# Projection bias added on GpSimd, and a context laid out by channel, in a decoder layer of attention, RWKV mixing and experts

### What does this kernel compute?

```python
# latent attention, 16 heads, latent width 72
Wdkv   = ln(x) @ latent_w + latent_b                     # [b, s, 72]
q      = einsum('btc,hcl->bhtl', ln(x), Wd_w) + Wd_b
attn   = softmax(mask(einsum('bhtl,bsl->bhts', q, Wdkv) / 4))
z      = einsum('bhts,bsl->bhtl', attn, Wdkv)            # -> [b, t, 16*72]
x      = x + z @ out_w + out_b
# two-directional RWKV of the context (k = v = ctx), gated by x
ek     = exp(ctx)
Af, Bf = scan over t of (ew*A + ek*ctx, ew*B + ek);  Ab, Bb the same backwards
cur    = exp(u + ctx)
x      = x + sigmoid(ln(x)) * (Af + Ab + cur*ctx) / (Bf + Bb + cur)
# 8 experts, two chosen for each token
x      = x + sum over chosen e of w_e * (silu(h @ gate_e) * (h @ up_e)) @ down_e,  h = ln(x)
```

### What was edited?

The output bias is loaded into all 128 partitions (`obb`). POOL adds it to `X` in eight pieces of two sequences, each after the first layer norm of its group has read `X`; VectorE's addition of the projection waits for that too. The two bias matmuls of each sequence go, and their rows with them. The context is laid out on the host as [channel of 128, half, sequence, token], so that a load brings channels onto partitions; the transposes on TensorE go, ScalarE's exponential and VectorE's product read the loaded tile `CX`, and the next load waits for the product (`s_evv`) where it waited for the transposes. A scan step no longer takes a turn on `TR2`.

```diff
     def stage_a(g):
         yield from own(a_norm(g), "norm")
         yield from a_kv(g)
+        yield from a_bias(g)
+
+    def a_bias(g):
+        for i in (2 * g, 2 * g + 1):
+            emit("xb", i)
+            yield from rest(5)
...
         while len(ctx_in) <= g:
             yield -1
-        yield from tr2_turn()
         emit("w1", g, k)
         if k == 1 and g + 1 < NG:
             emit("ctx", g + 1)
             ctx_in.append(g + 1)
-        tr2_used()
         yield 0.6
...
-    beside = [[(0, first()), (0, stage_a(1)), (0, own(ln1_stats(2), "norm")), (0, own(ln1_stats(3), "norm")), (19, stage_a(2)), (35, stage_a(3))],
+    beside = [[(0, first()), (0, stage_a(1)), (5, a_bias(0)), (0, own(ln1_stats(2), "norm")), (0, own(ln1_stats(3), "norm")), (19, stage_a(2)), (35, stage_a(3))],
...
-        CX = cxa[:, 0:1024].rearrange("p (b c) -> p b c", b=GB)
+        CX = cxa[:, 0:1024].rearrange("p (k b t) -> p k b t", k=2, b=GB)
...
-            if name in ("w1", "wb"):
+            if name == "wb":
                 tr2_free[s] = last2
...
-            elif name == "w1":
-                last2 = (s_evv, nth(*s))
...
             def load_ctx(g):
                 if g:
-                    sp.wait_ge(s_w1, nth("w1", g - 1, 1))
-                e.dma_start(CX, cv[:, GB * g:GB * (g + 1), :]).then_inc(s_ctx, 16)
+                    sp.wait_ge(s_evv, nth("w1", g - 1, 1))
+                e.dma_start(CX, ctxin[:, :, GB * g:GB * (g + 1), :]).then_inc(s_ctx, 16)
...
             def project(b, i):
...
-                    for a in range(2):
-                        e.matmul(o, onr[:, :], obr[:, a, :], start=a == 0, stop=False)
                 for m in range(*PARTS_O[i]):
-                    p = e.matmul(o, zP[b // NB % 2][:, m, 128 * (b % NB):128 * (b % NB) + 128], Ow[:, m, :], start=False, stop=m == NQ - 1)
+                    p = e.matmul(o, zP[b // NB % 2][:, m, 128 * (b % NB):128 * (b % NB) + 128], Ow[:, m, :], start=m == 0, stop=m == NQ - 1)
...
-            def transpose_ctx(g, k):
-                pe.wait_ge(s_ctx, 16 * (g + 1))
-                tr2_wait("w1", g, k)
-                for b in range(GB):
-                    p = e.transpose(TR2[:, 128 * b:128 * b + 128], CX[:, b, 128 * k:128 * k + 128], ident[:, :])
-                p.then_inc(s_w1, 1)
...
-                             (obf[0:1, :], ob.rearrange("(a c) -> a c", a=1))):
+                             (obb, ob.rearrange("(a c) -> a c", a=1).broadcast_to([128, C]))):
...
             def ctx_exp(g, k):
                 n = nth("w1", g, k)
-                ac.wait_ge(s_w1, n)
+                ac.wait_ge(s_ctx, 16 * (g + 1))
...
-                e.activation(epv, trv, ACT.Exp).then_inc(s_wexp, 1)
+                e.activation(epv, CX[:, k], ACT.Exp).then_inc(s_wexp, 1)
...
             def add_x1(i):
                 v = X[:, 2 * i:2 * i + 2, :].rearrange("p b c -> p (b c)")
                 ve_.wait_ge(s_O, 8 * (i + 1))
+                ve_.wait_ge(s_xb, i + 1)
                 e.tensor_tensor(v, PO[:, 0, :], v, ALU.add).then_inc(s_add, 1)
...
-                e.tensor_tensor(evv, trv, epv, ALU.mult).then_inc(s_evv, 1)
+                e.tensor_tensor(evv, CX[:, k], epv, ALU.mult).then_inc(s_evv, 1)
...
+            def add_bias(i):
+
+                xb = X[:, 2 * i:2 * i + 2, :]
+                po.wait_ge(s_xn, 2 * nth("xn", 1, i // 2, 0, 2))
+                po.wait_ge(s_small, N_SMALL)
+                e.tensor_tensor(xb, xb, obb.unsqueeze(1).broadcast_to([128, 2, C]), ALU.add).then_inc(s_xb, 1)
```

More of the change, by code:

```diff
@@ L620, in build @@
         Lw = sb("Lw", [128, 2, 2, L], f32r, s1)
-        obr = sb("obr", [1, 2, C], f32r, s1)
-        onr = sb("onr", [1, 128], f32r, s1)
         s1.close()
@@ L667, in build @@
         ios = piece(32).rearrange("p (b e) -> p b e", e=NE)
-        obf = piece(256)
+        obb = piece(256)
         RUN = piece(NE)
@@ L684, in build @@
         xv = x.rearrange("b t c -> t b c")
-        cv = ctxin.rearrange("b t c -> t b c")
         ov = out.rearrange("b t c -> t b c")
@@ L726, in build @@
         s_zh = [[sem(f"z_packed_half{i}{j}") for j in range(2)] for i in range(2)]
-        s_O, s_add = sem("projected"), sem("x1_added")
-        s_w1, s_wexp, s_evv, s_wcu, s_wcw = sem("ctx_transposed"), sem("ek"), sem("ekv"), sem("cur_k"), sem("cur_kv")
+        s_O, s_xb, s_add = sem("projected"), sem("x_biased"), sem("x1_added")
+        s_wexp, s_evv, s_wcu, s_wcw = sem("ek"), sem("ekv"), sem("cur_k"), sem("cur_kv")
         s_scan, s_wsum, s_wrcp, s_wb, s_wk = sem("scans"), sem("wkv_sums"), sem("wkv_rcp"), sem("wkv_transposed"), sem("wkv_ready")
@@ L751, in build @@
         IDX = len(POOLC) + NG + 2
-        ACTC = {n: i + 1 for i, n in enumerate(("lw", "identr", "mask", "ut", "onem", "onr", "wd", "ob", "ew", "eu"))}
-        DVEC = {n: i + 1 for i, n in enumerate(("lw", "wd", "ob", "wdb", "wdbh", "ios", "ecap", "jio", "run"))}
+        ACTC = {n: i + 1 for i, n in enumerate(("lw", "identr", "mask", "ut", "onem", "wd", "ew", "eu"))}
+        DVEC = {n: i + 1 for i, n in enumerate(("lw", "wd", "wdb", "wdbh", "ios", "ecap", "jio", "run"))}
         N_SMALL = 7 * 16
@@ L1023, in project @@
                     pe.wait_ge(s_ow, 16)
-                    pe.wait_ge(s_cdve, DVEC["ob"])
                     pe.wait_ge(s_add, b // 2)
@@ L1133, in tensor_program @@
                     project(*a)
-                elif name == "w1":
-                    transpose_ctx(*a)
                 elif name == "wb":
@@ L1165, in scalar_program @@
             e.activation(onem[:, :], XN[:, 0, 0:128], ACT.Copy).then_inc(s_cact, 1)
-            e.activation(onr[:, :], XN[0:1, 0, 0:128], ACT.Copy).then_inc(s_cact, 1)
             ac.wait_ge(s_wd, 16)
@@ L1171, in constants @@
                 ac.wait_ge(s_small, N_SMALL)
-                e.activation(obr[:, 0, :], obf[0:1, :], ACT.Copy).then_inc(s_cact, 1)
                 e.activation(ew, xws, ACT.Exp).then_inc(s_cact, 1)
@@ L1185, in normalise @@
                 else:
-                    ac.wait_ge(s_cact, ACTC["onr"])
+                    ac.wait_ge(s_cact, ACTC["onem"])
                 for b in (q, q + 1):
@@ L1387, in constants @@
             def constants():
-                ve_.wait_ge(s_cact, ACTC["ob"])
                 ve_.wait_ge(s_small, N_SMALL)
-                sub_lo(obr[:, 1, :], obf[0:1, :], obr[:, 0, :]).then_inc(s_cdve, 1)
                 e.tensor_scalar(wdb_s, wdb_s, 0.25, None, ALU.mult).then_inc(s_cdve, 1)
@@ L1892, in gpsimd_program @@
                     probs(*a)
+                elif name == "xb":
+                    add_bias(*a)
                 elif name == "w6":
@@ L1942, in _lay @@
     a = {
-        "x": g["x"], "ctxin": g["ctx_1024"],
+        "x": g["x"], "ctxin": g["ctx_1024"].transpose(2, 0, 1).reshape(2, 128, B, T).transpose(1, 0, 2, 3),
         "lw": g["L0_attn_latent_w"].reshape(2, 128, L).transpose(1, 0, 2),
```

### Where does the old version spend its time?

The page is one execution under the profiler, slowest core; times in us unless marked ns, Lnnn a source line. Parts: engine busy times, 40 slices in busy tenths (PEclk is TensorE's granted clock), DMA queues, the critical chain, the costliest instruction groups (busy, mean ns, idle before and its releaser), DMA issues.

```text
span 662.0 us, 11266 instructions
## 1 busy us (share of the span) xinstructions
PE 563.6 (85%) x3778; PEld 492.2 (74%) x3778; DVE 421.4 (64%) x889; ACT 367.3 (55%) x997; POOL 329.7 (50%) x305
## 2 busy tenths in 40 slices
PE   1997869998979998999769768788689999999991
PEld 0885657776768876778556547787689999999991
DVE  4468575565876739856653766768257777777760
ACT  4376535755658544645453335356357767767651
POOL 3374736515254276632631462245557777676533
PEclk9999989999999997999997987779689999999997
DMA  6234453553445322523321158436678887888710
GB/s 218 98 55 68 60 71 64 67 85 56 64 83 98 53 42 54 103 70 60 49 62 51 27 170 264 135 74 132 178 190 222 230 223 217 230 231 217 183 34 0
DMA packets 55422, 75.92 MB, mean 115 GB/s; under 512 B 11394, under 2 KB 44804, under 8 KB 55108
## 3 DMA queue, kind: packets, MB, share of 16 engines
q1 hardware_dynamic: 44234, 63.32, 39.2%
q0 software_dynamic: 10384, 11.86, 9.4%
q10 hardware_dynamic: 746, 0.02, 0.1%
HBM read 48.90 MB, written 10.40 MB: 90 GB/s over the span
## 4 chain that ended last, share of the span: by engine, by line
PE 45%; DVE 15%; issue 12%; POOL 12%; ACT 7%; DMA 6%; POOLq 1%; SPq 0%; another core or an unknown queue 0%; ACTq 0%; DVEq 0%
PE P L922 20%; PE PO L922 9%; PE PO L1035 4%; POOL xs L1839 4%; PE P L1000 3%; PE P L1018 3%; ACT EB L1227 3%; POOL EB L1803 3%; DVE small L1467 2%; DVE ZT L1482 2%; DVE arena L1504 2%; DVE arena L1506 1%; PE P L1080 1%; DMA qT<-qP 1%; DMA out<-Y,TK 1%
## 5 line engine op out<-in xcount | busy, mean ns | idle before, releaser
L922 PE MATMUL P<-GT,WF 128*128 128x256 f32 x1104 | 150.3, 296 | 7.0 <-DVE GT L1377 2.7
L1227 ACT ACTIVATE EB<-P,small 128x128 f32<-128x128 f32 x256 | 90.4, 365 | 115.0 <-DVE small L1467 109.3
L1803 POOL TENSOR_TENSOR EB<-EB,small 128x512 f32<-128x512 f32 x64 | 76.0, 1189 | 156.7 <-DVE small L1471 156.6
L922 PEld LDWEIGHTS P<-GT,WF 128*128 128x128 f32 x1104 | 143.9, 203 | 7.9 <-issue 4.9
L1880 POOL DMA_INDIRECT out<-Y,TK x46 | 74.7, 1624 | 74.3 <-ACT Y L1316 57.5
L1018 PE MATMUL P<-PT,V 128*72 128x512 f32 x128 | 69.4, 625 | 21.7 <-DVE ZT L1482 18.2
L1853 POOL DMA_INDIRECT cxa<-xd,TK x46 | 61.5, 1337 | 39.2 <-DMA TK<-xs 29.1
L1000 PEld LDWEIGHTS P<-KT,qT 72*128 72x128 f32 x512 | 68.4, 195 | 9.7 <-DMA qT<-qP 6.4
L1035 PE MATMUL PO<-Ow,zP 128*128 128x256 f32 x288 | 75.2, 402 | 0.0
L1000 PE MATMUL P<-KT,qT 72*128 72x128 f32 x512 | 69.5, 279 | 5.1 <-DMA qT<-qP 4.6
L922 PE MATMUL PO<-WF,HR 128*128 128x256 f32 x552 | 72.2, 289 | 0.0
(11 more groups left out here) (188 smaller groups left out, 935.3 us busy)
## 6 DMA issues: line engine op xcount, KB each, us to landing
WR<-wf SPq DMA_DIRECT2D x33, 512.0 KB
arena<-wf SPq DMA_DIRECT2D x33, 512.0 KB
qT<-qP SPq DMA_DIRECT2D x63, 128.0 KB
zP<-ZT SPq DMA_DIRECT2D x80, 72.0 KB
zP<-ZT SPq DMA_DIRECT2D x96, 36.0 KB
X<-x SPq DMA_DIRECT2D x4, 512.0 KB, 6.1
cxa<-ctxin SPq DMA_DIRECT2D x4, 512.0 KB, 6.0
out<-X SPq DMA_DIRECT2D x3, 512.0 KB, 3.8
```

The source lines that it names most:

```text
L922: r = e.matmul(o, lt(a), rt_(b), start=start and n == 0, stop=stop and n == 2, skip_group_check=skip)
L1227: e.activation(EB[i][:, j, :], S[:, 128 * j:128 * j + 128], ACT.Exp, bias=NM[i][:, j:j + 1], accum_out=SM[i][:, j:j + 1]).then_inc(s_exp, 1)
L1803: e.tensor_tensor(EB[i][:, :, :], EB[i][:, :, :], SM[i].unsqueeze(2).broadcast_to([128, 4, 128]), ALU.mult).then_inc(s_prob, 1)
```

### How long did it take before?

| | |
|---|---|
| time, median of 3 | 665.09 us (662.04 to 667.08) |
| the profiled execution, own time | 663.67 us |
| its span in the trace | 662.0 us |
| mean granted clock of TensorE | 0.941 |
| TensorE matmul busy | 563.6 us (85%) |
| TensorE weight load busy | 492.2 us (74%) |
| VectorE busy | 421.4 us (64%) |
| ScalarE busy | 367.3 us (55%) |
| POOL (GpSimd) busy | 329.7 us (50%) |
| chain that ended last | TensorE 45%, VectorE 15%, issue 12%, POOL 12%, ScalarE 7%, DMA 6% |

### Did it help?

Faster: a run takes 2.8% less time than it did.

The changed kernel took 643.83 us in the median of 4 runs (641.06 to 645.62), beside 663.57 us before (659.59 to 667.08, 4 runs). The ratio is 0.9724, 95% interval 0.9666 to 0.9783: about 18 us less, where 8 were forecast and 664 to 650 us was the range. The profiled execution has a span of 644.0 us at a mean granted clock of 0.937 (before 0.941).

A forecast was written before the change was run, and what follows sets the result against it. The prediction took TensorE to bound the attention stage, with latencies sharing the bound from 350 to 400 us. Removed matmuls and transposes gave 8 us, the rest mostly absorbed: 665 - 8 = 657 us, range 650 to 664 us.

The forecast's parts named there:

- The step that failed: Attention stage: scans skip transposition-bank turns, context loads may hold transfers three times, a few us each; idle time absorbs most.
- The removed work: TensorE, attention stage: 32 bias matmuls, 8.2 us, and 32 context transposes, 5.0 us; 7 to 10 us gained, 8 likeliest.
- the dense part: Attention where TensorE is busy 185 of 200 us, 100 to 300 us; transposes' 5.0 us count at 60 to 80%.
- near holes: Attention where TensorE already has idle gaps; half the bias matmuls lie there, so their 8.2 us count at half to 70%.
- The feared cost, the held transfer queue: Attention's transfer queue: context loads wait for VectorE's product, holding queries and z behind them, three times, a few us each.
- The prediction's slower case: Attention: qT and zP transfers 4 us late at three loads, moved order adds 3 us; 672 us, chance of slower 0.08.
- The small terms: Attention: eight POOL additions of about 1.19 us, 9.5 us in all; exponential and product reading SBUF, 1.6 us at most.
- the 100 ns allowed: ScalarE's exponential (607 ns) and VectorE's product (691 ns), now reading SBUF, each stay within 100 ns, off the path.

### Why the forecast of 8 us fell short of 18

**The main cause: the moved order of the side work, and not the removed matmuls, gave about half of the gain, all of it in the first 40 of the attention's 64 units; the bias matmuls removed from the units behind gave about 8 us.** With the new order alone, all bias matmuls and transposes kept, the kernel took 652.3 us where the one before took 662.4 (ratio 0.9879, interval 0.9793 to 0.9966). In the profiled executions (a stretch is timed from VectorE's copy of the mixed result of its first unit to that of its last) units 0 to 40 took 215.4 us before, 204.5 with the new order alone and 204.9 in the changed kernel; units 40 to 63 took 129.9, 129.6 and 121.9.

**The step that failed** was the sentence that the order also moves and that the stage's idle time absorbs most of this. The prediction entered the order as a risk only. It looked for its effect at the turns on the transposition bank, whose removal changes nothing in the list of steps, and not at the new bias steps, whose pauses of five turns hand the allowance of the side work to the context's scans and sums. These moved by one to three units. At one place, units 36 to 40, that matters most: before, four indirect scatters of POOL, 0.95 to 0.98 us each with 0.30 us between them, stood between two pairs of the context's sums. VectorE's scan waited 6.43 us for the last sum, the copy of the mixed result stood behind the scan, TensorE stood 3.68 us for it and then worked 5.4 us at 1.2 GHz, half of its 2.4. These four units took 27.2 us; after the change, 19.3, and 19.9 with the order alone. Moving nothing but the scatters behind the sum in the old kernel brought the stretch to 21.9 us.

**The removed work: its total was about right, and that was luck; where it pays was wrong.** The prediction counted 13.2 us of TensorE time and took 8 of them: the transposes at 60 to 80%, as they lay in the dense part, and the bias matmuls at half to 70%, as half of them lay near holes. On top of the new order the removal brought 8.5 us by the medians (652.3 to 643.8), but not from the dense part. Up to unit 40, where all 32 transposes and 16 of the 32 bias matmuls had stood, it brought nothing that shows beside the added work (204.5 and 204.9 us). Behind it, where only 14 bias matmuls had stood, it brought 7.7 us, and most of that from unit 52 on, 5.6 us for six matmuls that had taken TensorE 2.3 us, where TensorE has stops and runs part of the time at 1.2 GHz. In every kernel that kept the bias matmuls the units from 40 on took 129.6 to 130.3 us, in every one without them 119.4 to 122.2. So these matmuls, near holes, were worth more than their own time, not less.

In the old order the units from 40 on gained as much, and the units ahead of them lost it. With all of the work changed the kernel took 664.8 us (ratio 1.0062), as units 0 to 40 took 224.5 us where they had taken 215.4, 5.0 us of this in units 16 to 24, where the transfer queue was held; with one load moved out of the way it took 658.9 (ratio 0.9959, about 3 us under before). Units 36 to 40 had no use for less work on TensorE in that order: with the work kept, with the bias matmuls gone, with everything gone, and with the additions left out too, they took 27.2, 27.2, 27.2 and 27.0 us, as POOL and VectorE set their length. The share of TensorE's busy time, 185 of the 200 us from 100 to 300 us, hid that; the stop of 3.7 us and its releaser were in the trace before the change.

**The feared cost, the held transfer queue, exists, but not in the changed kernel.** The prediction's slower case was that the context loads, waiting for VectorE, hold transfers behind them. The context load waits for VectorE's product where it waited for TensorE's transposes. In the old order the queue stood 7.4 us at that load, a transfer of queries behind it came late, TensorE stood 3.2 us, and units 16 to 24 took 50.0 us; with the load moved later in the queue its wait was 0.8 us and the units took 46.1. In the changed kernel all waits at that load together are 1.3 us. The mechanism of this slower case was right, its condition was not met.

**The small terms.** The additions on POOL took 1.39 us each in the mean (1.27 us in the median, one of 2.19), against the 1.19 us that was taken from the scaling of probabilities; leaving them out in the old order changed the time by nothing measurable (658.9 and 659.5 us). The exponential went from 607 to 640 ns, the product from 691 to 694: within the 100 ns allowed.

**The clock is no separate term.** Over the span, the time at 1.2 GHz was 78 us before and 81 us after. In the four units the clock fell inside the stop of TensorE, so the removed stop gives back more than its own length (3.7 us of idle time and some 2.7 us of slow running, half of the 5.4 us that TensorE worked at 1.2 GHz). Elsewhere more was lost: from 350 to 400 us the granted clock was 0.84 before and 0.78 after. The Trainium skill's page "TensorE: Matmul & The Clock Gate", section "HAM oscillation — how this bites in real kernels", tells the same of matmul loops that wait for DMA; the granted clock of 0.87 in this stretch, and of 1.00 once the stop is gone, agrees.

What stays open: why six bias matmuls behind unit 52 gave more than twice their own time (time at 1.2 GHz is part of it, and TensorE's wait for the transfer of the packed result, 4.0 us there with the new order alone and 1.9 after, may be another); whether the transposes gave anything that the additions used up in the new order, as only the old order was tried with the bias moved alone or without the additions; and the exact size of the order's share, as its interval reaches from 2 to 14 us. The split into units rests on one profiled execution of each kernel, in which the same instructions can differ by 1.7 us over eight units (41.7 and 43.4 us).

### What carries over to other kernels?

When a change adds or drops steps in a scheduler that hands out turns, compare the two lists of steps first: what the steps push aside can weigh more than what they do. Before counting removed work on the busiest engine as gain, look stretch by stretch at which of its stops end by another engine, and follow that chain; here a stop of 3.7 us led over a copy, a scan and a sum to scatters that nobody was waiting for. A removed instruction in a stretch with stops and a low clock is not worth less for that; here such ones gave most of what the removed work gave. Work that is not urgent should not stand in an in-order queue ahead of work that another engine's order hangs on.

### What did the runs show of the hardware?

An indirect scatter issued by POOL takes 0.97 us of it in the median, but one beside three VectorE scans took 4.67 us; and a scan, 1.20 us otherwise, took 2.06 us when it began 0.07 us after a POOL multiplication. Kernel before, POOL, then VectorE:

```profile
247.96 1.04 POOL L1803 TENSOR_TENSOR EB<-EB,small 128x512 f32<-128x512 f32 x1
...
251.19 4.67 POOL L1839 DMA_INDIRECT xs<-TKS,SL  x1 [0.30 <-issue]
```

```profile
251.64 1.20 DVE L1504 TENSOR_TENSOR_SCAN arena<-D,arena 128x517 f32<-128x517 f32 x1
252.76 1.20 DVE L1506 TENSOR_TENSOR_SCAN arena<-D,arena 128x517 f32<-128x517 f32 x1
253.88 1.20 DVE L1504 TENSOR_TENSOR_SCAN arena<-D,arena 128x517 f32<-128x517 f32 x1
```

The third scan ends at 255.08 us and the scatter at 255.86. The Trainium skill's page "SBUF — State Buffer", section "SBUF: two separate sides", says that a VectorE instruction with two SBUF inputs and a POOL instruction that reads SBUF take a shared pair of ports for the whole instruction, and that whichever starts second waits. The scan's 0.86 us of extra time agrees with that. The scatter's extra 3.7 us are close to the length of the three scans, 3.6 us. Of the 24 scatters before 400 us in this trace, 21 took 0.95 to 0.99 us, the first took 1.23, and the two beside these long scans took 1.74 and 4.67; in the run with the scatters held back one beside two such scans took 3.14 us. That the scans are the cause fits these figures, but no run took the scans away.
